# Layer norm's normalisation moved from eight VectorE pieces to one GpSimd operation per tile

### Which function is being tuned?

```python
def reference(x, A, W_B, b_B, W_C, b_C, w1, b1, w2, b2):   # x: (4, 8192, 1024)
    xn = (x - mean(x)) / sqrt(var(x) + 1e-5)               # layer norm, no gain
    Bx = xn @ W_B.T + b_B
    h[t] = tanh(A * h[t - 1] + Bx[t])                      # 8192 steps in sequence
    s = h @ W_C.T + b_C
    bw = lambda w: mean(abs(w), axis=1) * sign(w)          # binarised weights
    g = silu(gelu(xn @ bw(w1).T + b1) @ bw(w2).T + b2)     # hidden width 4096
    return x + s * g
```

### What was edited?

For all tiles but the first, the eight VectorE pieces are gone from the table of steps. GpSimd, once it has `1/sqrt(var + eps)`, normalises the 128 x 1024 tile in one operation. The aggregate of a tile waits until the previous tile's normalisation has read its mean. The transposes wait for the one operation in place of one piece each, and are placed at the step 16 after the aggregate; the copies out of PSUM follow from 30 steps after it. Since the table is filled in order, pieces placed later can move to other steps.

```diff
--- before.py
+++ after.py
@@ -115,11 +115,16 @@
 LN_STEP = {}
 
 
+def c_nq(n):
+
+    return 7 + n if n else 0
+
+
 def place_ln(n):
     st = place(DVE_FREE, LN_BASE[n], 9)
-    nm = place(DVE_FREE, st[8] + 5, 8)
-    ev = place(DVE_FREE, nm[7] + 12, 4)
-    for i, t in list(enumerate(st)) + list(enumerate(nm, 11)) + list(enumerate(ev, 23)):
+    ev = place(DVE_FREE, st[8] + 30, 4)
+    LN_STEP[n, 18] = st[8] + 16
+    for i, t in list(enumerate(st)) + list(enumerate(ev, 23)):
         LN_AT[t] = (n, i)
         LN_STEP[n, i] = t
 
@@ -228,7 +233,7 @@
 for _n in range(NPREP, NLN):
     place_ln(_n)
 for _n in range(1, NLN - 1):
-    assert LN_STEP[_n, 26] < LN_STEP[_n + 1, 18] and LN_STEP[_n, 18] < LN_STEP[_n + 1, 8]
+    assert LN_STEP[_n, 26] < LN_STEP[_n + 1, 18] + 12 and LN_STEP[_n, 18] < LN_STEP[_n + 1, 8]
 for _b in range(1, NB // 2):
     assert LN_STEP[LN_OF["s", 2 * _b + 1], 26] < bx_step(_b, 0) + 1
 
@@ -459,7 +464,7 @@
                     n = LN_LD[t]
                     what, k = LN_TILES[n]
                     src = xp if what == "s" else xm
-                    sync.wait_ge(s_nq, 8 * (n - 1))
+                    sync.wait_ge(s_nq, c_nq(n - 1))
                     sync.dma_start(out=xq[n % 2], in_=src[128 * k:128 * (k + 1), :]).then_inc(s_xq[n % 2], 16)
                 if t in XM_ST:
                     n = XM_ST[t]
@@ -571,6 +576,11 @@
                     i = gpsimd.tensor_tensor(out=rsq, in0=veq, in1=cneg, op=ALU.pow)
                     i._wait_ge(s_vq, n + 1)
                     i.then_inc(s_rq, 1)
+                    gpsimd.wait_ge(s_tq, n)
+                    i = gpsimd.tensor_scalar(out=xnq, in0=xq[n % 2], scalar1=mvq[:, 0:1], scalar2=rsq,
+                                             op0=ALU.subtract, op1=ALU.mult)
+                    i._wait_ge(s_rq, n + 1)
+                    i.then_inc(s_nq, 1)
 
 
         @blk.vector
@@ -583,13 +593,13 @@
                         i._wait_ge(s_xq[n % 2], 16 * (n // 2 + 1))
                     i.then_inc(s_bsq, 1)
                 elif i_ == 8:
+                    if n >= 2:
+                        vector.wait_ge(s_nq, c_nq(n))
                     i = vector.bn_aggr(out=mvq, in_=stq)
                     i._wait_ge(s_bsq, 8 * (n + 1))
                     i.then_inc(s_agq, 1)
                 elif 11 <= i_ < 19:
                     p = i_ - 11
-                    if p == 0 and n >= 1:
-                        vector.wait_ge(s_tq, n)
                     i = vector.tensor_scalar(out=xnq[:, 128 * p:128 * (p + 1)],
                                              in0=xq[n % 2][:, 128 * p:128 * (p + 1)],
                                              scalar1=mvq[:, 0:1], scalar2=rsq,
@@ -943,7 +953,10 @@
                 for c in range(DC):
                     i = tensor.transpose(out=tr_q[:, 128 * c:128 * (c + 1)],
                                          in_=xnq[:, 128 * c:128 * (c + 1)], identity=ident)
-                    i._wait_ge(s_nq, 8 * n + c + 1)
+                    if n == 0:
+                        i._wait_ge(s_nq, c + 1)
+                    elif c == 0:
+                        i._wait_ge(s_nq, c_nq(n + 1))
                 i.then_inc(s_tq, 1)
 
             def wc_mm(j, f):
```

### What does the profiler show before the change?

One profiled execution on the slowest core, in us unless ns is written; L12 is line 12 of the kernel. 1 busy time (PEld: TensorE's weight loads), 2 busy tenths in 40 slices (PEclk: granted clock), 3 DMA queues, 4 the chain that ended last, 5 costly groups with the idle time before them and its releaser, 6 DMA issues.

```text
span 3382.0 us, 68469 instructions; the slowest of 8 cores (3363.7 to 3382.0 us)
## 1 busy us (share of the span) xinstructions
PE 2068.4 (61%) x10280; PEld 1128.5 (33%) x10280; DVE 2902.0 (86%) x21633; ACT 2367.1 (70%) x18953; POOL 55.9 (2%) x149
## 2 busy tenths in 40 slices
PE   5666744566655665656666666666666666666541
PEld 3434422333333333333333333333333333333210
DVE  8888888999999999998888888888888888888876
ACT  7888866666666676666777776666666666676665
POOL 0000000000000000000000000000000000000000
PEclk6676666777777778777778878887887788888765
DMA  5545423544444544444444454554555555545321
GB/s 184 169 157 169 131 82 93 142 138 140 131 135 121 148 131 138 130 146 120 124 129 153 135 156 137 145 145 140 152 145 135 157 141 147 145 130 150 107 79 35
DMA packets 282321, 455.96 MB, mean 135 GB/s; under 512 B 31632, under 2 KB 162960, under 8 KB 277782
## 3 DMA queue, kind: packets, MB, share of 16 engines
q1 hardware_dynamic: 280512, 449.46, 45.4%
q0 software_dynamic: 1216, 2.11, 0.4%
q10 hardware_dynamic: 150, 0.02, 0.0%
HBM read 394.83 MB, written 58.72 MB: 134 GB/s over the span
## 4 chain that ended last, share of the span: by engine, by line
DVE 68%; ACT 27%; issue 3%; PE 1%; DMA 1%; SPq 0%; DVEq 0%; ACTq 0%
DVE pk L748 41%; ACT pk L881 18%; DVE pk L768 5%; DVE pk L779 5%; DVE xnq L593 4%; ACT d L909 3%; DVE stq L581 2%; ACT stage L891 2%; ACT h_odd L925 1%; DVE pk L643 1%; DVE pk L663 1%; DVE zb L669 1%; DVE raw L650 1%; DVE qb L676 1%; DVE hsT L633 1%
## 5 line engine op out<-in xcount | busy, mean ns | idle before, releaser
L881 ACT ACTIVATE pk<-pk 128x4 f32<-128x4 f32 x16126 | 1870.9, 159 | 981.9 <-DVE pk L748 975.6
L748 DVE TENSOR_TENSOR_SCAN pk<-pk,d 128x8 f32<-128x8 f32 x16126 | 2050.1, 173 | 455.9 <-ACT pk L881 448.2
L1062 PE MATMUL pk<-xfT,w1r 128*128 128x256 bf16 x4096 | 695.0, 327 | 983.3 <-ACT h_odd L925 469.4
L1062 PEld LDWEIGHTS pk<-xfT,w1r 128*128 128x128 bf16 x4096 | 434.8, 113 | 1282.6 <-issue 1166.7
L1034 PE MATMUL pk<-xsT,wb_sb 128*128 128x256 bf16 x1984 | 332.7, 324 | 0.0
L1080 PE MATMUL pk<-w2r,h_odd 128*128 128x512 bf16 x1024 | 291.2, 424 | 7.0 <-DMA w2r<-s_d 7.0
L768 DVE TENSOR_TENSOR pk<-pk,al 128x128 f32<-128x128 f32 x1024 | 288.6, 282 | 0.0
L779 DVE TENSOR_TENSOR pk<-pk,b_sb 128x128 f32<-128x128 f32 x1024 | 288.5, 282 | 0.0
L1034 PEld LDWEIGHTS pk<-xsT,wb_sb 128*128 128x128 bf16 x1984 | 204.6, 114 | 87.5 <-issue 25.3
L909 ACT ACTIVATE d<-pk 128x86 f32<-128x86 f32 x744 | 230.8, 310 | 0.0
L968 PE MATMUL pk<-wc_sb,hsT 128*128 128x512 bf16 x496 | 171.8, 510 | 0.0
(11 more groups left out here) (85 smaller groups left out, 1398.4 us busy)
## 6 DMA issues: line engine op xcount, KB each, us to landing
w1r<-s_d SPq DMA_DIRECT2D x512, 256.0 KB, 3.4
w2r<-s_d SPq DMA_DIRECT2D x1024, 128.0 KB, 3.3
raw<-w SPq DMA_DIRECT2D x32, 1024.0 KB, 6.0
xq<-xp SPq DMA_DIRECT2D x32, 512.0 KB, 4.0
s_d<-stage SPq DMA_DIRECT2D x64, 256.0 KB, 4.8
xq<-xm SPq DMA_DIRECT2D x32, 512.0 KB, 3.8
q_d<-qb SPq DMA_DIRECT2D x64, 256.0 KB, 2.4
raw<-xm SPq DMA_DIRECT2D x32, 512.0 KB, 5.5
```

Of the source, the lines that this page charges most:

```text
L748: i = vector.tensor_tensor_scan(out=u_ps[bk][t % 8], data0=h_in, data1=d1s, initial=0.0, op0=ALU.mult, op1=ALU.add)
L881: i = scalar.activation(out=h_out, in_=u_rd[bk][t % 8], func=AF.Tanh)
L1062: i = tensor.matmul(out=f1_ps[g % 2], lhsT=w1r[g % 3][:, 128 * dc:128 * (dc + 1)], rhs=xfT[i_ % 2][:, 256 * dc:256 * (dc + 1)], start=(dc ...
```

### How long did it take before?

| what (slowest core) | value |
|---|---|
| measured time, median of 3 runs | 3378.76 us |
| profiled execution: span | 3382.0 us |
| VectorE busy | 2902.0 us (86%) |
| ScalarE busy | 2367.1 us (70%) |
| TensorE busy | 2068.4 us (61%) |
| GpSimd busy | 55.9 us (2%), 149 instructions |
| scans L748 | 2050.1 us in 16126 records, mean 173 ns; idle before them 455.9 us, released by ScalarE 448.2 us |
| tanh L881 | 1870.9 us in 16126 records, mean 159 ns |
| normalising pieces L593 | 169.5 us in 512, mean 332 ns; first at 8.1 us, last at 1722.9 us |
| absolute values L787 | 256 pieces, first at 50.7 us, last at 431.1 us |
| chain that ended last | VectorE 68%, ScalarE 27%; scan L748 41%, tanh L881 18%, normalising pieces L593 4% |

### What did the forecast say?

The prediction took the recurrence, with VectorE waiting for ScalarE's tanh, to bound the kernel, not VectorE's throughput. From 3379 us, minus 1 for removed pieces, plus 6 for VectorE's waits, it reached 3384 us, range 3374 to 3398.

### What happened to the run time?

Change in run time: +0.39%.

The kernel after takes 3392.55 us (median of 5 runs, 3391.37 to 3394.0), the kernel before 3379.07 us on the same chip (median of 5, 3374.99 to 3381.07). The ratio is 1.0039, 95% interval 1.0027 to 1.0052: 13.5 us slower by the medians. The profiled execution of the kernel before had core 7 as its slowest: there cores 4 to 7 had 0.408 us and core 1 0.406, so core 7 of before and core 1 of after have steps of the same length.

What follows compares the result with a forecast made beforehand.

Steps and rivals of the forecast that it cites:

- within 0.2%: Whole kernel: the after time lies within 0.2% of the kernel before; chance 0.51.
- slower: Whole kernel: the after time is slower than before by over 0.2%; chance 0.42.
- The mechanism: VectorE's absolute values wait while a GpSimd pass reads SBUF, stopping the scans; about 6 us.
- Taking 167 us of work off VectorE shortens no step.: Recurrence steps: 504 pieces lie in the wait for ScalarE's tanh, so removing them saves 0 to 2 us.
- VectorE will wait where absolute values meet a pass, 14 meetings possible, half of them real, 0.8 us each: 6 us.: VectorE beside 14 tiles: a 1 to 2 us pass stops scans 0.5 to 1.2 us per meeting; about 6 us.
- the prediction's own rival, a pass of 2.5 us that stops nearly every tile for 1.4 us: GpSimd pass beside the absolute values, 14 tiles: 20 us, 3399 us; no separate chance given.
- No cost behind the last absolute value.: Passes behind 431 us, where there are no absolute values: no cost expected.
- The pass ends well before the transposes, so TensorE is not held.: TensorE's transposes: a pass of 1 to 2 us lies well inside the 16 steps (6.5 us) before them.

### Why the prediction came out as it did

The forecast was 3384 us in a range from 3374 to 3398, with "within 0.2%" the likeliest and "slower" close behind. Measured were 3392.55 us against 3379.07 us of the kernel before, 0.39% slower. The mechanism was right and its size too small; that the forecast came as near as it did is in part luck, since two errors in that size worked against each other.

The main cause: while a GpSimd pass normalises a tile, VectorE's absolute values of the weights (128 x 256, SBUF to SBUF) wait, and the recurrence waits behind them. In the kernel after, 23 of the 256 waited on each core; on the slowest core the 256 took 9.0 us more in all (80.8 us against 71.8), and the 23 steps concerned were 7.8 us longer. In runs beside a kernel before of 3377.79 us: with GpSimd doing only the tiles that do not run beside absolute values the kernel took 3378.5 us, ratio 1.0002; with GpSimd doing only the 16 tiles that do, 3387.97 us, ratio 1.0035; with the order of the kernel after and passes cut to 8 columns (most of the normalisation left out), 3381.27 us, ratio 1.0010, with no absolute value waiting.

- "Taking 167 us of work off VectorE shortens no step." Right. Steps stayed at 0.41 us, the scans' idle time for the tanh rose from 448.2 to 501.0 us, and the kernel that moved 47 tiles, whose passes met one absolute value and one scan of two SBUF operands in all, came out at the time of before (3378.5 against 3377.79 us). The chain that ended last had carried the removed pieces with 4%; after, ScalarE carries 31% where it had 27%.
- "VectorE will wait where absolute values meet a pass, 14 meetings possible, half of them real, 0.8 us each: 6 us." Right in kind; this is the term that was mis-sized. There were 23 waits of 0.39 us in the mean, 9.0 us of longer instructions and 7.8 us of longer steps. The pass was estimated at 1 to 2 us from a fill of 512 columns in 0.52 us and measured 3.79 us, so each of the 15 passes among the absolute values met one or two of them; against that, each wait was half as long as assumed, because a pass blocks only for a part of its length. This is the luck: the prediction's own rival, a pass of 2.5 us that stops nearly every tile for 1.4 us, already came to 20 us, and the real pass was longer still.
- "No cost behind the last absolute value." Nearly right. The last pass fell beside scans that read two operands from SBUF, and one of these took 1.08 us in place of 0.17, which made its step 0.9 us longer. One small piece on the bias that reads two SBUF operands had lost 0.9 us of its step earlier, among the absolute values. The prediction looked only for the absolute values.
- "The pass ends well before the transposes, so TensorE is not held." Wrong in the reason, and 2 us were left out. TensorE did stand still for the pass, 36 times and 86.5 us in all (for the pieces of before 188.2 us), and nothing paid for that. But in two tiles the transposes came 7 us behind the end of the pass: in the moved order TensorE had the sums of absolute values to run ahead of them, and VectorE's copies waited 2.1 us. With passes of 8 columns these two waits stayed, at 2.7 us, so they belong to the moved order and not to GpSimd's speed.
- The sum, by the lengths of the steps: 7.8 + 0.9 + 0.9 + 2.2 = 11.8 us, of 13.5 measured by the medians.

The Trainium skill, "SBUF — State Buffer", section "Who interferes with whom", states that VectorE shares one pair of ports with GpSimd and takes it in a two-port mode or with two SBUF inputs. The traces agree on who waits, if the absolute values run in such a mode, which their speed suggests (281 ns for 256 columns) and no run shows by itself. In the stretches of a pass that block, only the absolute values, the piece on the bias and a scan with two SBUF operands were lengthened (longest 944, 1177 and 1076 ns on core 1), while scans that read the state from PSUM (longest 182 ns of the 569 that began 0.2 to 1.33 or 3.0 to 3.93 us into a pass) and copies out of PSUM (275 ns) were not. They differ from the page on how long: it has the loser blocked for the whole instruction, and here it was part of it.

### What carries over to other kernels?

Where a latency loop sets the time, as the scan and the tanh that wait for each other do here, work taken off an engine that waits in that loop can be worth nothing, and the chain's share for that work doesn't say otherwise: look whether a step with the piece is longer than one without. Before work goes to GpSimd, list what VectorE runs beside it, and look for instructions from SBUF to SBUF that move two elements where others move one (the absolute values took 281 ns for 256 columns, the statistics 276 ns for 128) or that have two SBUF operands; copies out of PSUM, 275 ns for 256 columns, did not wait. Each meeting is paid nearly in full by the loop behind it (a wait of 0.49 us made its step 0.45 us longer). The same move cost nothing measurable for the 47 tiles whose passes met only two such instructions (3378.5 us against 3377.79).

### What did the runs show of the hardware?

A GpSimd pass of 128 x 1024 (float32 to bfloat16, subtract and multiply by per-partition scalars) takes 3.79 us; one of 128 x 8 takes 0.40 us. Between the two that is 3.3 ns for each further column.

A pass blocks the absolute values in two stretches only. Over the eight cores of the kernel after, 80 of them began 0.39 to 0.78 us into a pass, and all ended 1.33 to 1.45 us into it; 104 began 3.02 to 3.53 us into one and waited, and ended 3.93 to 4.02 us into it; of the 210 that began between 1.0 and 3.0 us none took more than 0.30 us.

Instructions with two SBUF operands waited in the first stretch: on each core a bias piece that began 0.15 us into a pass ended 1.32 to 1.33 us into it, and a scan that began 0.14 to 0.23 us into the last pass ended 1.22 to 1.24 us into it. In the second stretch the scans with two SBUF operands did not wait: of the 34 that began 3.0 to 3.93 us into the last pass, over the eight cores, none took more than 0.19 us. What GpSimd does in each stretch no run shows.
